# Landmark systems solved in four groups within the token and output stages, in place of a stage between them

**Profiler page.** One profiled execution on the slowest core, in us unless ns is written; L12 is line 12 of the kernel. 1 busy time (PEld: TensorE's weight loads), 2 busy tenths in 40 slices (PEclk: granted clock), 3 DMA queues, 4 the chain that ended last, 5 costly groups with the idle time before them and its releaser, 6 DMA issues. The chain is left out here.

```text
span 1876.7 us, 37062 instructions
## 1 busy us (share of the span) xinstructions
PE 1638.8 (87%) x11116; PEld 1585.7 (84%) x11116; DVE 1411.1 (75%) x4275; ACT 830.8 (44%) x1582; POOL 428.5 (23%) x532
## 2 busy tenths in 40 slices
PE   2899999999999999995007999999999999999997
PEld 2788888888888888885007999999999999999997
DVE  3788778888778888775975777777777777777773
ACT  3467666667666667643102333333333333333322
POOL 1243333443334443332310100110011011001100
PEclk9999999999999999998558999999999999999998
DMA  3122211121211122112010110111011111101110
GB/s 91 43 64 65 63 46 53 59 63 63 63 46 52 60 63 63 50 40 93 19 55 9 52 53 26 51 51 51 26 51 51 35 42 51 51 26 51 51 34 19
DMA packets 72824, 93.47 MB, mean 50 GB/s; under 512 B 31647, under 2 KB 51169, under 8 KB 72513
## 3 DMA queue, kind: packets, MB, share of 16 engines
q1 hardware_dynamic: 71184, 91.05, 16.1%
q10 hardware_dynamic: 1584, 1.77, 0.3%
HBM read 53.41 MB, written 39.39 MB: 49 GB/s over the span
## 5 line engine op out<-in xcount | busy, mean ns | idle before, releaser
L402 PE MATMUL bank<-w,b_hid 128*128 128x284 f32 x2304 | 334.3, 299 | 7.3 <-DVE b_hid L1479 7.0
L402 PEld LDWEIGHTS bank<-w,b_hid 128*128 128x128 f32 x2304 | 311.8, 189 | 15.0 <-DVE b_hid L1479 12.9
L402 PE MATMUL bank<-b_xt,w 128*128 128x384 f32 x1536 | 317.3, 342 | 0.0
L402 PEld LDWEIGHTS bank<-b_xt,w 128*128 128x128 f32 x1536 | 267.9, 189 | 0.0
L1402 ACT ACTIVATE b_hid<-bank 128x384 fp32r<-128x384 f32 x256 | 126.0, 492 | 258.2 <-PE bank L1337 258.2
L1436 POOL TENSOR_TENSOR b_yy<-b_yl,bz 128x272 f32<-128x272 f32 x32 | 23.2, 726 | 683.9 <-DMA b_yl<-y_spill 683.9
L1479 DVE SCALAR_TENSOR_TENSOR b_hid<-bank,b_hid 128x384 fp32r<-128x384 f32 x256 | 132.5, 550 | 18.9 <-ACT b_hid L1402 18.4
L1278 PE MATMUL bank<-b_yy,b_pq 128*128 128x136 f32 x384 | 52.6, 289 | 101.2 <-DMA b_pq<-pq_spill 101.2
L1278 PEld LDWEIGHTS bank<-b_yy,b_pq 128*128 128x128 f32 x384 | 49.9, 199 | 101.4 <-DMA b_pq<-pq_spill 101.4
L815 POOL TENSOR_TENSOR a_h<-a_h,a_ln_g 128x256 f32<-128x256 f32 x64 | 45.4, 733 | 391.3 <-ACT a_h L742 391.3
L841 POOL TENSOR_TENSOR a_ks<-a_kw,a_ks 128x400 fp32r<-128x400 f32 x64 | 102.0, 1593 | 82.7 <-ACT a_ks L777 82.7
(11 more groups left out here) (219 smaller groups left out, 4033.9 us busy)
## 6 DMA issues: line engine op xcount, KB each, us to landing
a_x<-in_x SPq DMA_DIRECT2D x64, 256.0 KB, 4.2
h_spill<-a_h SPq DMA_DIRECT2D x32, 384.0 KB, 2.4
pq_spill<-a_pq SPq DMA_DIRECT2D x32, 384.0 KB, 2.4
b_pq<-pq_spill SPq DMA_DIRECT2D x32, 384.0 KB, 3.2
b_h<-h_spill SPq DMA_DIRECT2D x32, 384.0 KB, 3.7
out<-b_out SPq DMA_DIRECT2D x32, 384.0 KB, 2.6
a_h<-in_txt SPq DMA_DIRECT2D x32, 128.0 KB, 2.0
s_w<-in_w SPq DMA_DIRECT2D x1, 1136.0 KB, 9.0
```

Source lines behind the costliest of these rows:

```text
L402: mm = pe.matmul(out, a, b, start=start and n == 0, stop=stop and n == len(passes) - 1)
```

**Old kernel.**

| | us |
|---|---|
| median of three runs | 1880.97 |
| the profiled execution | 1878.32 |
| its span in the profile | 1876.7 |
| TensorE matmul busy | 1638.8 (87%) |
| VectorE busy | 1411.1 (75%) |
| ScalarE busy | 830.8 (44%) |
| GpSimd busy | 428.5 (23%) |

**Computes.**

```python
# token mixing, per sample
num, den = ew @ (exp(k) * v), ew @ exp(k)
h = layernorm((sigmoid(q) * num / den) @ out_w + out_b + flatten(x))
h = concatenate([h, txt])                                   # 384 tokens
# landmark attention, 16 heads
Phi_Q, Phi_K = exp(-C_Q / temperature), exp(-C_K / temperature)
W = exp(-W_sq / temperature) + REG * eye                    # small square system per head
Y = solve(W, [Phi_K.T @ V, sum(Phi_K)])                     # 17 right sides
h = h + (Phi_Q @ Y / norm) @ Wo.T + bo
# feed-forward with routed low-rank experts
h = h + mole(relu(mole(layernorm(h), W1, ...)), W2, ...)
```

**Modification.** The solve stage is gone for systems of 16. A `Solver` issues the same elimination one group at a time, 139 VectorE instructions for each, as a generator of single steps. Group 0 is taken in the token stage: from turn 16 on one step stands ahead of every second operation of the chain that makes the inverse deviation (9 in a turn), and what is left at turn 33 is issued there. Groups 1 to 3 are taken in the output stage: one step ahead of each of the 18 operations of that chain and one behind each of the 8 hidden steps (26 in a turn). The output weights are loaded and split in the token stage's first turns, in tiles that are not yet in use there. VectorE's and SyncE's turns of both stages are written out in place of a loop. The loads and stores of the groups stand in SyncE's list, and the output stage's load of a group's first sample waits for its store.

```diff
 def pipeline(eng, stages, peel=4, unrolled=False):
...
+    if unrolled:
+        for t in range(N + peel - 2):
+            turn(t, t // 2, t % 2)
+        return
...
 def inverse_deviation(ve, x, ST, RS, made, part, between=None):
...
     def follow(back=1):
+        if between:
+            between(n[0])
         if back and n[0]:
             ve.wait_ge(made.sem, made.upto(x, n[0] - back))
...
 # systems_phase (token stage)
+            size = half * (M + GE)
+            plain_weights = [(flat["pk"][:, 0:F], w1p[:, 0, :]), (flat["pq"][:, 0:F], w1p[:, 1, :]),
+                             (flat["kw"][:, 0:2 * M], ins["wo"].rearrange("p a m -> p (a m)")),
+                             (flat["xn"][0:3 * G3, 0:F + M], ins["lora_b"]),
+                             (flat["pk"][:, 0:size], w2p[:, 0:half, :].rearrange("p f m -> p (f m)")),
+                             (flat["pq"][:, 0:size], w2p[:, half:FC, :].rearrange("p f m -> p (f m)"))]
...
+        FIRST = 4
...
+            def load_weights(x):
+                if x.s == 0:
+                    for dst, src in plain_weights[:FIRST]:
+                        sy.dma_start(dst, src).then_inc(b_loaded[0], 16)
+                    sy.dma_start(t.bo[:, :], ins["bo"].broadcast_to([P, M])).then_inc(b_loaded[0], 16)
+                    sy.dma_start(t.r1[:, :, :], ins["r1"]).then_inc(b_loaded[0], 16)
+                if x.s == 1:
+                    sy.wait_ge(b_low, 2)
+                    for dst, src in plain_weights[FIRST:]:
+                        sy.dma_start(dst, src).then_inc(b_loaded[1], 16)
+
+            def load_group(x):
+                for g, when in ((0, 14), (1, 22), (2, 33)):
+                    if x.s == when:
+                        for i in range(2):
+                            sy.wait_ge(w_stored[i], 64 * (g + 1))
+                            sy.wait_ge(z_stored[i], 64 * (g + 1))
+                        if g == 2:
+                            solver.store(sy, 0)
+                        solver.load(sy, g)
+
+            if solver:
+                pipeline(sy, [(2, load_txt), (6, store_z), (0, load_x), (0, load_weights), (3, store_h), (5, store_w),
+                              (5, store_pq), (0, load_group, 6)], peel=8, unrolled=True)
...
+            def high_weights(x):
+                if isinstance(x.s, int) and x.s < 2:
+                    act.wait_ge(b_loaded[x.s], 16 * (FIRST + 2 if x.s == 0 else len(pairs) - FIRST))
+                    for whole, hi, _ in (pairs[:FIRST], pairs[FIRST:])[x.s]:
+                        act.activation(hi, whole, ACT.Copy).then_inc(b_high, 1)
+                if isinstance(x.s, int) and x.s == 2:
+                    act.wait_ge(b_low, len(pairs))
...
-                               (3, take_xt), (4, kernels_q), (3, take("ak")), (3, take("aq"))], peel=6)
+                               (3, take_xt), (4, kernels_q), (3, take("ak")), (3, take("aq")), (0, high_weights)],
+                         peel=6)
...
+            def low_weights(x):
+                if isinstance(x.s, int) and x.s < 2:
+                    for n in range(FIRST) if x.s == 0 else range(FIRST, len(pairs)):
+                        whole, hi, lo = pairs[n]
+                        po.wait_ge(b_high, n + 1)
...
+                            po.tensor_tensor(lo, whole, hi, ALU.subtract).then_inc(b_low, 1)
+                        po.wait_ge(b_low, n + 1)
...
-                    inverse_deviation(ve, x, ST, RS, rs_made, part)
-                return step
+                    weave = solver and x.s + (2 if part == 2 else 1) >= 16
+                    inverse_deviation(ve, x, ST, RS, rs_made, part, weave and solver.every_other(ve, 0))
+                return step
+
+            def solve_rest(x):
+                if x.s == 33:
+                    solver.finish(ve, 0)
...
-                (1, stats(0), 1), (1, stats(1), 1)] + at_once, peel=6)
+                (1, stats(0), 1), (1, stats(1), 1)] + at_once + ([(0, solve_rest, 4)] if solver else []),
+                     peel=6, unrolled=bool(solver))
+
+
+SOLVE_STEPS = 9 * SMALL - 5
+
+
+class Solver:
...
+    def load(self, sy, g):
+        sy.dma_start(self.a[:, g % 2, 0:SMALL, :].rearrange("p k j -> p (k j)"), self.w_sys[g])\
+            .then_inc(self.loaded[g % 2], 16)
+        sy.dma_start(self.zl[:, g % 2, :, :].rearrange("p k r -> p (k r)"), self.z_sys[g])\
+            .then_inc(self.loaded[g % 2], 16)
+
+    def store(self, sy, g):
+        sy.wait_ge(self.stepped, (g + 1) * SOLVE_STEPS)
+        sy.dma_start(self.y_sys[g], self.yo[:, g % 2, :, :].rearrange("p k r -> p (k r)"))\
+            .then_inc(self.stored[g % 2], 16)
+
+    def steps(self, ve, g):
...
+        def follow():
+            if n[0]:
+                ve.wait_ge(self.stepped, n[0])
+            n[0] += 1
+            return ve
...
+        for j in range(SMALL):
+            m = rows - j
+            if j:
+                follow().tensor_tensor(ROW[:, 0:j], A[:, j, 0:j], DI[:, 0:j], ALU.mult).then_inc(self.stepped, 1)
+                yield
+                follow().tensor_tensor(PR[:, 0:m, 0:j], A[:, j:rows, 0:j],
+                                       ROW[:, 0:j].unsqueeze(1).broadcast_to([P, m, j]), ALU.mult)\
+                    .then_inc(self.stepped, 1)
+                yield
+                follow().tensor_reduce(RD[:, 0:m], PR[:, 0:m, 0:j], AX_X, ALU.add).then_inc(self.stepped, 1)
+                yield
+                follow().tensor_tensor(A[:, j:rows, j], A[:, j:rows, j], RD[:, 0:m], ALU.subtract)\
+                    .then_inc(self.stepped, 1)
+                yield
+            follow().reciprocal(DI[:, j:j + 1], A[:, j, j:j + 1]).then_inc(self.stepped, 1)
+            yield
...
+    def every_other(self, ve, *groups):
+        return lambda n: n % 2 and next(self.run(ve, *groups), None)
+
+    def finish(self, ve, *groups):
+        for _ in self.run(ve, *groups):
+            pass
...
 # output_phase (output stage)
+            def groups(x):
+                if x.s in (6, 11, 16):
+                    solver.store(sy, (1, 2, 3)[(x.s - 6) // 5])
+                if x.s == 6:
+                    solver.load(sy, 3)
+
+            def solved(x):
+                if x.s % 8 == 0:
+                    sy.wait_ge(solver.stored[x.s // 8 % 2], 16 * (x.s // 16 + 1))
+
+            if solver:
+                pipeline(sy, [(3, store), (0, groups), (0, solved), (0, load)], peel=6, unrolled=True)
...
-                    inverse_deviation(ve, x, ST, RS, rs_made, part)
-                return step
+                    inverse_deviation(ve, x, ST, RS, rs_made, part,
+                                      solver and (lambda n: next(solver.run(ve, 1, 2, 3), None)))
+                return step
+
+            def solve(x):
+                next(solver.run(ve, 1, 2, 3), None)
...
+            extra = [(0, solve)] if solver else []
+            hid = [[(2, low_hid(i))] + extra for i in range(FC)]
...
 # computation
+        solver = Solver(nc, ctx, t, spill) if slots == SMALL else None
+        if solver:
+            weights()
         with ExitStack() as scope:
             t.systems = systems_tensors(nc, scope, slots)
             landmark_tables(nc, ins, slots, t)
-            systems_phase(nc, ins, t, slots, spill)
...
-        solve_phase(nc, ins, t, slots, spill)
-        output_phase(nc, ins, out, t, slots, spill)
+            systems_phase(nc, ins, t, slots, spill, solver)
+        if not solver:
+            weights()
+            solve_phase(nc, ins, t, slots, spill)
+        output_phase(nc, ins, out, t, slots, spill, solver)
```

More of the change, by code:

```diff
@@ L1 @@
+import itertools
 from contextlib import ExitStack
@@ L82, in idle, with pipeline @@
         {"tensor": block.tensor, "scalar": block.scalar, "gpsimd": block.gpsimd}[name](lambda eng: None)
-def pipeline(eng, stages, peel=4):
+def pipeline(eng, stages, peel=4, unrolled=False):
     def turn(t, pair, u):
@@ L356, with inverse_deviation @@
 RSQRT_SEED = 0x5F3759DF
-def inverse_deviation(ve, x, ST, RS, made, part):
+def inverse_deviation(ve, x, ST, RS, made, part, between=None):
     y, neg, v, w, total, gap = (RS[:, i, :] for i in range(6))
@@ L423, in systems_tensors, with systems_phase @@
             for n, shape in shapes.items()}
-def systems_phase(nc, ins, t, slots, spill):
+def systems_phase(nc, ins, t, slots, spill, solver=None):
     hpc = P // slots
@@ L486, in systems_phase @@
         ring = Ring(order, free, t.banks, own={"den": (5,), "num": (6,), "h": (7,)}, shared=range(5))
+        plain_weights, pairs = [], []
+        if solver:
+            w1p, w2p = ins["w1"], ins["w2"]
+            half = FC // 2
+            flat = {n: v.rearrange("p a b c -> p (a b c)") for n, v in (("pk", PK[:, :, :, :]), ("pq", PQ[:, :, :, :]))}
+            flat["xn"] = XN[:, :, :, :].rearrange("p a b c -> p (a b c)")
+            flat["kw"] = KW[:, :, :].rearrange("p a b -> p (a b)")
+            size = half * (M + GE)
[4 more added lines that the diff above has]
```

(117 more changed lines are left out.)

**Effect.** Faster: a run takes 1.8% less time than it did.

The changed kernel takes 1847.89 us (median of four runs, 1845.80 to 1851.28) against 1880.74 for the kernel before. The ratio is 0.9824, with a 95% interval of 0.9809 to 0.9839. It is 33 us faster, 1.8 per cent; 51 were forecast.

A forecast was written before the change was run, and what follows sets the result against it. TensorE was taken as the busiest engine in both stages (184 of 200 us, 395 of 400), idle 101.2 us between them. 1881 - 91 + 14 (start) + 13 (token) + 10 (output) + 3 (fill) = 1830 us, range 1803 to 1860.

The forecast's parts named there:

- The main cause of the gain: Between token and output stages: TensorE's 101.2 us idle during the solve shrinks to an estimated 10, removing about 91 us.
- a longer fill: Output stage: 3 us added for the longer fill of its pipeline.
- The output stage: the step that failed: Output stage: 26 solve steps, 5.4 us a turn against VectorE's 7.5 us idle, cost 10 us over 16 turns.
- The strongest way to a slower kernel: VectorE's fixed order makes TensorE wait for nearly all 116 us of solve steps, start at 14 us: 1920 us; slower 0.05.
- The token stage: Token stage: nine solve steps, 1.9 us in turns of about 26 us; 13 us of 29 lengthen the kernel.
- The start: Program start: 2 MB of weights land and are copied before ScalarE's second turn, GpSimd's subtractions stretch VectorE; 14 us added.

**Why the prediction was right, and where its sum was wrong.**

The kernel was forecast at 1830 us, in a range of 1803 to 1860, and takes 1847.9 (before: 1880.7). The gain is 1.8 per cent, a little under the 2 per cent from which a change is called faster here, so by that line the outcome is "same", which was given a chance of 0.02 against 0.93 for faster. The main cause of the gain is the one named: the solve stage, in which TensorE stood idle for 101.2 us, is off the path, and TensorE now waits 7.1 us there. Between the last turn of the token stage and the first of the output stage 91.1 us are gone; 91 less 3 for a longer fill were forecast. That the time fell within the range is in part luck: the cost in the output stage was six times as large as forecast, and a gain of 16.7 us that the sum did not have made up for a third of that.

**The output stage: the step that failed.** The prediction let 10 us through for three groups' steps, since 26 steps (5.4 us, by estimate) would fit into VectorE's 7.5 us of idle time a turn. They cost 60 us against the kernel before: the 15 turns with steps take 30.9 us each instead of 27.0. The idle time was there (7.1 us; the turn was taken as 28.4 us and is 27.0), but the conclusion was false, because VectorE's steps run in the order of its list, and the idle time lies elsewhere in it. The 18 steps within the chain of the inverse deviation stand ahead of the sixth of eight hidden steps, for which TensorE had waited 0.3 to 0.5 us in every second turn or so even before; more than half of VectorE's idle time (2.56 and 1.45 us of a turn) lies behind the eighth, where it waits for ScalarE and TensorE. From the statistics to the sixth hidden step VectorE now needs 10.2 us instead of 7.1. TensorE waited 32.9 us in 14 turns for the hidden steps, 2.35 us a turn, against 2.8 us in 400 us before. Behind a wait of 3.27 us its granted clock was 0.51 for 5 us, which is the lower of its two levels, 1.2 GHz; over 400 us its mean was 0.94, which by estimate is 24 us of lost clock (6 per cent of 400) in 13 turns, 1.9 us a turn. The two make 4.2 us a turn, 0.2 of which TensorE had waited before, and the turns are 4.0 us longer. That the place is the cause, and not the load, is shown: with the same 26 steps moved out of that stretch, most of them to where VectorE had been idle, the kernel took 1806.3 us, 44.8 us of the loss in these turns came back, and VectorE was busy for 365 of 400 us instead of 303. With the elimination left out the kernel took 1777.4 us; so 63.4 us is the full price of the steps in the output stage as they were placed, and about 19 us as they were moved. How the 44.8 us divide into wait and clock was not tried apart; the division above is by the rows.

**The strongest way to a slower kernel** was that TensorE would wait for nearly all of the 116 us of steps, which gave 1920 us. Its mechanism, a wait made by the fixed order, came true and its size did not: the kernel takes 70.5 us less with the elimination left out, and by the estimate above some 24 of these are lost clock and not wait. It did not win because the solve stage's 91 us are more.

**The token stage.** 13 us of 29 were forecast for group 0's steps. They cost 9.0 us (436.9 us for turns 14 to 31, and 427.9 without elimination). Only 9 steps go into a turn there, at its end and in the next turn's beginning, and the turns grow from 25.2 to at most 26.4 us. The term was 4 us high.

**What the prediction left out.** It gave the loops written out no time. The kernel before with its turns written out and nothing else takes 1863.9 us, 16.7 less. In the changed kernel this shows as the -4.5 us of token turns 3 to 14, and hides group 0's cost in turns 14 to 31 (+2.0 instead of +9.0). Without it the changed kernel would have stood just above the range, at 1848 + 17 = 1865 us if the two add, an estimate.

**The start.** 14 us were forecast and 8.8 came: 4.5 to the first reciprocal, since ScalarE waits for 2 MB of weights until 40.7 us and copies them before its first exponential (44.3 us instead of 37.4), and 4.3 in the next three turns. That first part is as forecast. The stretching of VectorE beside GpSimd's subtractions is there too (4.04 us for an operation that had taken 1.96) but explains little: with the elimination left out the same operation took 2.07 us, and the three turns still 60.5 instead of 57.2. In the kernel before with only its turns written out they took 59.4, so perhaps half of the 4.3 us comes from that; the cause of the rest was not traced.

In sum: -91.1 + 59.6 + 2.0 - 4.5 - 1.6 + 8.8 = -26.8 us between the profiled spans (1876.7 and 1849.6); the medians are 33 us apart.

The Trainium skill, Perfetto Trace Analysis, Optimization Strategy, says that where the most contended engine changes in the course of a kernel, interleaving the regimes may help. The runs here agree: the kernel with the VectorE-bound stage woven into two TensorE-bound ones is faster than with the stages apart. They also show on what it depends: with one and the same interleaved work the kernel takes 1848 or 1806 us, by the places alone, against 1881.

**What to carry to other kernels.**

Before work is woven into an engine's fixed list, find where in the turn that engine waits, and where the engine at the limit waits for it; idle time counts only at its own place. Steps ahead of an operation for which the bounding engine already waits, however briefly, go onto the path: in the turn shown, VectorE's stretch ahead of it grew by 3.1 us, and TensorE's wait from 0.40 to 3.27. With waits of 1.5 to 3.5 us TensorE's clock asked nearly as much again here. Time a structural side effect of a change, here loops written out, by itself: it was worth as much as half the net gain.

**What the runs showed of the hardware.**

A wait of 3.27 us of TensorE between bursts of work was enough to take its granted clock from 1.00 to 0.51 for about 5 us. So were, for a shorter time, waits of 1.5 to 2.8 us in other turns of the same kernel, the shortest of them 1.52 us; but one of 1.98 us left it at 1.00, so the length of the wait alone does not decide it. Waits of 0.4 us in the kernel before, and up to 1.15 us inside the turns of the kernel with its steps moved, left it at 1.00.

A VectorE operation with two SBUF inputs that started beside a running GpSimd operation ended only behind it: the solve step with 170 elements took 1.82 us where its neighbour with 153 took 0.43, and GpSimd's addition ran from 1179.77 for 1.85 us:

```profile
1179.77 1.85 POOL L1644 TENSOR_TENSOR b_h<-b_h,bo 128x768 f32<-128x768 f32 x1 [1.39 <-DMA b_h<-h_spill]
```

The Trainium skill, SBUF — State Buffer, section on SBUF's two separate sides, says that the port pair shared by VectorE and GpSimd is an exclusive lock and that the loser is fully blocked. The trace agrees: VectorE's operation ends 0.3 us behind GpSimd's. In this kernel the stretch falls ahead of the sixth hidden step before and after the change (1.70 and 1.82 us), so it is no part of the difference, but it uses up slack at the place where TensorE waits.

The loops of VectorE and SyncE cost about 0.5 us in a token turn (25.65 us with loops, 25.15 without) and 16.7 us in the whole kernel. Whether branches, register arithmetic or waits against registers take it was not tried.
